# Eight-batch SSM, attention and quantised FFN on one core: when and how the FFN weights are quantised and transposed, and a loop unrolled on SyncE

### What does this kernel compute?

```python
h = tok(...)                                   # (8, 192, 512): kernels of a state-space layer
h = concatenate([h, txt], axis=1)              # (8, 320, 512)
h = h + attn(layernorm(h), Wq, Wk, Wv, Wo, bo) # 32 query heads of 16, 8 key/value heads, 320 tokens
h = h + ffn(layernorm(h), w_gate, w_up, w_down)

def quant_weight(w):                           # gate, up: (2048, 512); down: (512, 2048)
    scale = mean(abs(w)) + 1e-5
    return clip(round(w / scale), -1, 1), scale
def qlinear(x, w):
    wq, ws = quant_weight(w)
    xq, xs = quant_act(x)                      # rows to 8-bit integers
    return einsum('bsi,oi->bso', xq, wq) * xs * ws
ffn = lambda x: qlinear(silu(qlinear(x, w_gate)) * qlinear(x, w_up), w_down)
```

### Which lines change?

The eight gate and up pieces of the prologue become sixteen halves of 128x1024, one for each step of batches 1 to 4: SyncE loads a half, ScalarE rounds it in unit 1, VectorE subtracts and clips in unit 5, and a transposing DMA writes it into `gT` or `uT`, whose layout becomes (128, 4, 16, 128). The down weights' eight halves move from batch 7 to batches 5 to 7. All 24 halves use two staging buffers. TensorE's block transposes of weights and the clips out of PSUM are gone. SyncE's loop over batches is written out for each batch. The order of the moments and of `rest1` in VectorE's prologue changes.

```diff
+        wst = [carve(HALF) for _ in range(2)]
+        wqb = [carve(HALF // 2).bitcast(BF16) for _ in range(2)]
+        DOWN = 16
+        ROUNDS = {(6, 0, 1): 16, (6, 1, 1): 17, (6, 3, 1): 18, (7, 0, 1): 19, (7, 1, 7): 20, (7, 1, 8): 21, (7, 2, 7): 22, (7, 2, 8): 23}
+        QUANTS = {(6, 0, 5): 16, (6, 1, 5): 17, (7, 0, 7): 18, (7, 0, 9): 19, (7, 2, 0): 20, (7, 2, 2): 21, (7, 3, 0): 22, (7, 3, 2): 23}
+        LOADS = {(5, 1): (16,), (5, 2): (17,), (6, 2): (18,), (6, 3): (19,), (7, 1): (20, 21), (7, 2): (22, 23)}
+        TURNS = {(5, 0): (15,), (7, 0): (16, 17), (7, 1): (18, 19), (7, 2): (20, 21), (7, 3): (22, 23)}
...
# SyncE
+                def load_half(n):
+                    if n >= 2:
+                        sp.wait_ge(s_wq, n - 1)
+                    k, r, h = half_at(n)
+                    if n < DOWN:
+                        src = I["w_up" if k else "w_gate"][512 * r + 256 * h:512 * r + 256 * h + 256, :].rearrange("(i p) f -> p i f", p=128)
+                        sp.dma_start(wst[h].rearrange("p (i f) -> p i f", i=2), src).then_inc(s_wl[h], 16)
+                    else:
+                        sp.dma_start(wst[h], I["w_down"][128 * r:128 * r + 128, HALF * h:HALF * h + HALF]).then_inc(s_wl[h], 16)
+                def turn_half(n):
+                    k, r, h = half_at(n)
+                    sp.wait_ge(s_wq, n + 1)
+                    if n == DOWN:
                         wait(sp, c_pj, c_pj.this(NB - 1))
+                    dst = P["uT" if k else "gT"][:, r, 8 * h:8 * h + 8, :] if n < DOWN else dT[h][:, :, 128 * r:128 * r + 128]
+                    sp.dma_start(dst, wqb[h], transpose=True).then_inc(s_wt[h], 16)
...
+                        for n in TURNS.get((b, p), (4 * b + p - 5,) if 1 <= b <= 4 and b + p > 1 else ()):
+                            turn_half(n)
+                        for n in LOADS.get((b, p), (4 * b + p - 3,) if 3 <= 4 * b + p < 19 else ()):
+                            load_half(n)
...
-                batches(sp, step)
+                for b in range(NB):
+                    step(b, b % 2, lambda d: 0 <= b + d < NB)
# TensorE
-                def piece(n):
...
-                    for c in range(4):
-                        for t in range(4):
-                            ins = nc.tensor.transpose(PT[n % 2][:, 512 * c + 128 * t:512 * c + 128 * t + 128],
-                                                      qb[n % 2][:, 512 * t + 128 * c:512 * t + 128 * c + 128], P["identb"][:])
-                            ins = mm(ps[n % 2], xqT[par][:, c, :], P[w][:, c, 512 * n:512 * n + 512], start=(c == 0), stop=(c == 3))
+                            ins = mm(ps[n % 2], xqT[par][:, c, :], P[w][:, n, c::4, :], start=(c == 0), stop=(c == 3))
# ScalarE: load_piece and round_piece leave the prologue
+                            if known is None and unit == 1:
+                                round_half(b * 4 + p - 4, p % 2, 1 - par)
+                            elif (known, p, unit) in ROUNDS:
+                                n = ROUNDS[known, p, unit]
+                                round_half(n, n % 2, 2)
# VectorE: quantise and copy_out leave the prologue
+                            if known is None and unit == 5:
+                                quantise_half(b * 4 + p - 4, p % 2)
+                def quantise_half(n, h):
+                    dve.wait_ge(s_wr, n + 1)
+                    dve.wait_ge(s_wt[h], n * 8 + 16 - 8 * h)
+                    nc.vector.tensor_scalar(wqb[h], wst[h], ROUND, 1.0, ALU.subtract, ALU.min).then_inc(s_wc, 1)
+                    dve.wait_ge(s_wc, n + 1)
+                    nc.vector.tensor_scalar(wqb[h], wqb[h], -1.0, None, ALU.max).then_inc(s_wq, 1)
```

More of the change, by code:

```diff
@@ L504, in attention_phase @@
         MT = OA[0:NT, 384:512]
-        SLOTS = 3
         H0, TX, st = P["H0"], P["TX"], P["st"]
[L507 to L511, removed]
         NTI, HID, HALF = NB * SEQ // 128, 2048, 1024
-        dst_ = [carve(HALF) for _ in range(3)]
+        wst = [carve(HALF) for _ in range(2)]
+        wqb = [carve(HALF // 2).bitcast(BF16) for _ in range(2)]
         bias = carve(L)
-        hqT = [P["room"][:, at[0] - L - 3 * HALF + HALF * i:at[0] - L - 3 * HALF + HALF * (i + 1)].bitcast(BF16)
-               .rearrange("p (k t) -> p k t", k=16) for i in range(2)]
+        hqT = [t.bitcast(BF16).rearrange("p (k t) -> p k t", k=16) for t in wst]
+        DOWN = 16
[3 more added lines that the diff above has]
+        TURNS = {(5, 0): (15,), (7, 0): (16, 17), (7, 1): (18, 19), (7, 2): (20, 21), (7, 3): (22, 23)}
         dT = [qp[:].rearrange("p n s t -> p (n s t)")[:, 0:8 * L].rearrange("p (k f) -> p k f", k=8),
               xw[:, 0:4 * L].bitcast(BF16).rearrange("p (k f) -> p k f", k=8)]
-        dqb = [xw[:, 4 * L + L * i:5 * L + L * i].bitcast(BF16) for i in range(2)]
         p0 = pr[0].rearrange("p k j t -> p (k j t)")
@@ L552, in attention_phase @@
         s_xo = m.sem("norm_rows_stored")
-        s_ld = [m.sem(f"piece_loaded{r}") for r in range(SLOTS)]
         s_tot = m.sem("totals_ready")
@@ L557, in attention_phase @@
         s_inv = m.sem("inverse_scales")
[L558 to L561, removed]
         C = lambda name, n: Count(m, name, n)
@@ L583, in attention_phase @@
         s_bo = m.sem("bias_loaded")
[L584 to L588, removed]
+        s_wl = [m.sem(f"weights_half_loaded{i}") for i in range(2)]
+        s_wr = m.sem("weights_rounded_plus")
+        s_wc = m.sem("weights_clipped_above")
+        s_wq = m.sem("weights_quantised")
+        s_wt = [m.sem("weights_turned0"), m.sem("weights_turned1")]
         ca = [C("norm_rows_loaded0", 16), C("norm_rows_loaded1", 16)]
@@ L619, in batches @@
         def batches(eng, step):
-            step(0, 0, lambda d: 0 <= d < NB)
+            step(0, 0, lambda d: 0 <= d < NB, 0)
             with eng.Fori(0, (NB - 4) // 2) as i:
                 for u in range(2):
-                    step(i * 2 + 1 + u, 1 - u, lambda d: True)
+                    step(i * 2 + 1 + u, 1 - u, lambda d: True, None)
             for b in range(NB - 3, NB):
-                step(b, b % 2, lambda d: 0 <= b + d < NB)
+                step(b, b % 2, lambda d: 0 <= b + d < NB, b)
         def wait_moved(eng, c, b, p, before=0):
@@ L711, in load_outputs, with half_at @@
                     sp.dma_start(aT[par][:, p, :], src[:, :, 0:D, :]).then_inc(c_ol[p % 2].sem, 16)
+                def half_at(n):
+                    if n < DOWN:
+                        return n // 4 % 2, n // 8 * 2 + n % 4 // 2, n % 2
+                    return 2, (n - DOWN) // 2, n % 2
                 def load_half(n):
[L714 to L722, removed]
+                    if n >= 2:
+                        sp.wait_ge(s_wq, n - 1)
+                    k, r, h = half_at(n)
+                    if n < DOWN:
+                        src = I["w_up" if k else "w_gate"][512 * r + 256 * h:512 * r + 256 * h + 256, :].rearrange("(i p) f -> p i f", p=128)
[6 more added lines that the diff above has]
+                    if n == DOWN:
                         wait(sp, c_pj, c_pj.this(NB - 1))
-                    sp.dma_start(dT[h][:, :, 128 * r:128 * r + 128], dqb[n % 2], transpose=True).then_inc(s_dt[n % 2], 16)
+                    dst = P["uT" if k else "gT"][:, r, 8 * h:8 * h + 8, :] if n < DOWN else dT[h][:, :, 128 * r:128 * r + 128]
+                    sp.dma_start(dst, wqb[h], transpose=True).then_inc(s_wt[h], 16)
                 def load_rows(t, par):
@@ L743, in step @@
                         if last and p == 0:
-                            for n in range(3):
-                                load_half(n)
                             sp.dma_start(bias, I["bo"].partition_broadcast(128)).then_inc(s_bo, 16)
@@ L766, in step @@
                             store_outputs(*((b - 1, 3) if p == 0 else (b, p - 1)))
[L767 to L771, removed]
                         if last and p == 3:
@@ L806, in _ @@
                 store_parts(0, 4)
-                batches(sp, step)
+                for q in s_wt:
+                    sp.sem_inc(q, 16)
+                for b in range(NB):
+                    step(b, b % 2, lambda d: 0 <= b + d < NB)
                 load_outputs(NB - 1, 1, 2, True)
@@ L947, in project_out, with step @@
                             ins.then_inc(c_wo.sem, 1)
-                def step(b, par, has):
+                def step(b, par, has, known):
                     for p in range(NP):
@@ L1042, in _ @@
                 for n in range(3):
-                    if n == 2:
-                        piece(0)
                     for c in range(4):
                         project(0, n, c)
-                piece(1)
                 for i in range(3):
                     values(0, i)
-                piece(2)
-                piece(3)
                 for p in range(2):
@@ L1058, in _ @@
                             project(0, 3 + p, unit)
-                        if (p, unit) in ((0, 2), (0, 5), (0, 8), (1, 5)):
```

(99 more changed lines are left out.)

4 lines of the change are left out of this document (removed).

### What does the profiler show before the change?

How to read it: one execution, slowest core, us unless ns; L and a number is a source line. 1 busy time by engine, 2 the same in 40 slices (tenths; PEclk the granted TensorE clock), 3 DMA queues, 4 the chain that set the end, 5 groups by cost and what they waited for, 6 DMA issues and landing times.

```text
span 1025.0 us, 20291 instructions
## 1 busy us (share of the span) xinstructions
PE 898.9 (88%) x6906; PEld 463.5 (45%) x6906; DVE 722.9 (71%) x1544; ACT 600.7 (59%) x879; POOL 206.6 (20%) x272
## 2 busy tenths in 40 slices
PE   2239955799999999999999999998888999999996
PEld 2138834354454453454544544532223554555542
DVE  6876575957576776677775777766456788888872
ACT  6935356556555554555554555545542777777775
POOL 0049512001011111011110111110032233433320
PEclk9559967879899999999999999998799999999998
DMA  5094089624243343343432543427551122212211
GB/s 189 6 364 164 1 270 310 202 59 132 80 146 112 108 139 110 108 146 108 137 114 87 149 131 101 131 84 220 146 169 42 52 83 71 61 61 65 89 42 42
DMA packets 87624, 123.72 MB, mean 121 GB/s; under 512 B 19136, under 2 KB 52736, under 8 KB 87040
## 3 DMA queue, kind: packets, MB, share of 16 engines
q1 hardware_dynamic: 80960, 109.81, 35.6%
q10 hardware_dynamic: 6592, 12.98, 3.8%
HBM read 81.79 MB, written 38.54 MB: 117 GB/s over the span
## 4 chain that ended last, share of the span: by engine, by line
PE 71%; DVE 9%; ACT 3%; issue 2%; DMA 1%; POOL 1%; ACTq 0%; SPq 0%; DVEq 0%; POOLq 0%
PE attention_ST L1069 13%; PE attention_PJ L914 10%; PE attention_R L835 9%; PE attention_ST L855 8%; PE attention_OA L871 7%; PE attention_PJ L942 7%; PE attention_PJ L1085 7%; PE attention_OA L873 4%; DVE attention_mx L1415 3%; PE attention_PJ L922 2%; PE attention_PJ L886 2%; DVE room L1430 1%; PE attention_OA L1077 1%; DMA room<-outs_scratch 1%; PE attention_R L1077 1%
## 5 line engine op out<-in xcount | busy, mean ns | idle before, releaser
L1415 DVE TENSOR_REDUCE attention_mx<-attention_R 128x1 f32<-128x320 f32 x640 | 282.6, 483 | 152.8 <-PE attention_R L835 149.7
L835 PE MATMUL attention_R<-attention_ks,attention_qs 96*128 96x320 bf16 x640 | 155.2, 312 | 25.5 <-DVE attention_mx L1415 17.1
L1179 ACT ACTIVATE attention_pr<-attention_ST 128x640 f32<-128x640 f32 x160 | 112.3, 703 | 108.6 <-PE attention_ST L855 107.3
L1179 ACT ACTIVATE room<-attention_ST 128x640 f32<-128x640 f32 x160 | 112.3, 703 | 101.5 <-PE attention_ST L855 97.1
L855 PE MATMUL attention_ST<-attention_qs,attention_ks 98*128 98x320 bf16 (+1 forms) x768 | 145.7, 310 | 1.9 <-ACT room L1179 1.7
L835 PEld LDWEIGHTS attention_R<-attention_ks,attention_qs 96*128 96x128 bf16 x640 | 55.3, 98 | 151.6 <-DVE attention_mx L1415 83.8
L1340 POOL TENSOR_TENSOR attention_qp<-attention_rr,attention_qp 128x320 bf16<-128x320 f32 x40 | 33.0, 824 | 360.6 <-ACT attention_qp L1154 360.6
L914 PE MATMUL attention_PJ<-attention_xw,wqT 128*128 128x320 f32 x256 | 95.5, 474 | 4.4 <-DVE attention_rr L1408 2.9
L1069 PE MATMUL attention_ST<-gT,room 128*128 128x512 bf16 x320 | 83.2, 383 | 4.1 <-DVE room L1604 3.9
L1069 PE MATMUL attention_ST<-uT,room 128*128 128x512 bf16 x320 | 83.0, 382 | 0.0
L1607 DVE SCALAR_TENSOR_TENSOR attention_pr<-attention_ST,attention_sc,room 128x512 f32<-128x512 f32 x80 | 59.9, 749 | 31.5 <-ACT room L1327 30.1
(11 more groups left out here) (223 smaller groups left out, 1508.0 us busy)
## 6 DMA issues: line engine op xcount, KB each, us to landing
attention_qs<-parts_scratch SPq DMA_DIRECT2D x192, 80.0 KB, 2.7
outs_scratch<-room SPq DMA_DIRECT2D x32, 320.0 KB, 2.5
room<-h_scratch SPq DMA_DIRECT2D x40, 256.0 KB, 3.0
parts_scratch<-attention_qp SPq DMA_DIRECT2D x40, 240.0 KB, 2.3
room<-outs_scratch SPq DMA_DIRECT2D x32, 160.0 KB
attention_aT<-outs_scratch SPq DMA_DIRECT2D x32, 160.0 KB
out_dram<-room SPq DMA_DIRECT2D x20, 256.0 KB, 2.9
room<-in_L_ffn_w_gate_dram SPq DMA_DIRECT2D x4, 1024.0 KB, 8.9
```

Source lines behind the costliest of these rows:

```text
L835: mm(R[:, k, 0:SEQ], qsf[p][0:KR, 128 * t:128 * t + 128], ks[par][0:KR, 2 * p + t // 10, :], start=True, stop=True).then_inc(c_m.sem, 1)
L1179: nc.scalar.activation(pr[p % 2][:, unit // 2, 2 * (unit % 2):2 * (unit % 2) + 2, :], ST[n % 2][:, :, 0:SEQ], ACT.Exp).then_inc(c_e.sem, 1)
L1415: nc.vector.reduce_max(mx[p % 2][:, t:t + 1], R[:, t % 2, 0:SEQ], axis=AX.X).then_inc(c_mr.sem, 1)
```

### How long did it take before?

| what | value |
|---|---|
| median of 3 runs | 1028.17 us |
| profiled execution, its own time | 1026.8 us |
| profiled execution, span | 1025.0 us |
| PE, DVE, ACT, POOL busy | 898.9, 722.9, 600.7, 206.6 us |
| mean granted PE clock | 0.932 of full speed |
| chain that ended last | PE 71%, DVE 9%, ACT 3% |
| q1 (all of SyncE's and ScalarE's transfers but a few) | 80960 packets, 109.81 MB, 35.6% |

### What did the forecast say?

In the prologue no engine was full and a DVE, ACT and PE chain mattered; PE bound batches 1 to 4. Sum: 1028 - 18 + 5 - 2 = 1013 us, range 1003 to 1024.

### Faster or slower?

The kernel now needs 1.2% less time.

The changed kernel takes 1015.22 us (median of 4 runs, 1012.51 to 1016.59), beside 1027.47 us (four runs as well) for the kernel before; the ratio on record is 0.9875, 95% interval 0.9859 to 0.9892, where these two medians would give 0.9881. Its profiled execution spans 1012.3 us, 12.7 us less than the 1025.0 us of before. First the kernel before: prologue, batches 1 to 4, batch 7, and what follows the start of the last SiLU.

A forecast was written before the change was run, and what follows sets the result against it.

The forecast's parts named there:

- The prologue, forecast 18 us: Prologue, 130 to 205 us: roundings and clips (14.2 us) leave, plus 4 us for waits and block transposes; minus 18 us.
- The reloaded megabytes leave the DMA as well, so keys and queries come no later: Prologue: eight reloaded megabytes leave a nearly full DMA (share 0.86), so first key and query parts come no later; no separate size.
- Batches 1 to 4, forecast 5 us: Batches 1 to 4: 16 halves' ACT and DVE bursts now and then hold PE, 0.3 us each; plus 5 us.
- Batch 7, forecast 2 us less: Batch 7: work thins out, PE busy 15.9 of 20 us; half of the down halves leave, giving some 2 us.
- Nothing for the transposing transfers and the unrolled loop: Transposing transfers meet a DMA share of 0.41, issued a step after their data is ready; they and SyncE's unrolling cost nothing.
- The way to a slower kernel: Each of 16 steps: shared-queue transfers delayed, bursts back in full, 37 us against 20 saved, 1045 us; chance of slower 0.08.

### Why was the prediction right?

The main cause of the measured 12.3 us (0.9875, 0.9859 to 0.9892) is that batch 0 starts 15.8 us earlier, since the eight gate and up pieces left the prologue, and that little of their work is paid again in batches 1 to 4, where it went (3.0 us), because TensorE bounds those batches and the other engines have room. Putting back only VectorE's sixteen passes over 128x2048 (about 20 us of its time) moved the start of batch 0 from 189.8 back to 205.0 us, and the kernel took 1029.2 us, as long as the one before.

**The prologue, forecast 18 us, measured 15.8 us.** The step took the roundings and clips that stood in the chain of waits, 14.2 us, and added 4 us for the waits between them and for TensorE's block transposes. The mechanism was right and the term 2.2 us too large. Most of the miss is a new end of the prologue. TensorE's first scores of batch 0 came 17.4 us earlier (187.3 for 204.7 us), near the 18 us. But the first exponential waits for the store of ScalarE's last normalised rows, 3.17 us in the chain, and came 1.6 us later behind the scores than before. With these normalisations back ahead of two copies, as the kernel before had them, that wait was gone, and VectorE's row maxima and TensorE bound. How the 17.4 us divide between the 14.2 and the 4 us was not measured: VectorE's passes put back alone return 15.2 us, with none of the waits for ScalarE and none of the block transposes. So the reading of the chain got the total nearly right, but VectorE's passes alone, without the handing over, were enough to hold nearly all of it.

**"The reloaded megabytes leave the DMA as well, so keys and queries come no later": right, and it mattered more than it was given.** With the eight loads alone put back the stores of the key and query parts landed in 7.5 us and not 2.4 us, batch 0 started at 196.6 us, and the kernel took 1023.4 us. The first row maximum went from 163.8 to 172.0 us; it had stood at 174.3 us before, but it is no measure of the loads, since with VectorE's passes alone and no loads it stood at 174.8 us. So the gain needed the loads to leave as well, though by how much is known only from that kernel, whose loads lay closer together than those of before (14.4 us each to landing for 8.3). ScalarE's roundings alone held batch 0 to 196.1 us (1021.0 us). The three costs lay over each other, and the longest of them alone, VectorE's, brings back nearly the whole time.

**Batches 1 to 4, forecast 5 us, measured 3.0 us.** The estimate was a quarter of each burst at all sixteen halves. Without the halves the same batches take 282.4 us and with them 284.8 us, 2.4 us; but one batch without them ran at a lower clock, and at an equal clock they cost 3.9 us. So the term was less oversized than the 3.0 us say. The wait that is new on TensorE is 2.3 us: four waits of about 0.6 us, one in each batch, where ScalarE's rounding of 1.24 us stands between two copies of the transposed input. The other twelve halves, all of VectorE's clips, and the transfers show no new wait of TensorE; the other 1.6 us stay open. Of the 19.8 us of ScalarE and 17.7 us of VectorE put into these batches, 3 to 4 us came back in the time.

**Batch 7, forecast 2 us less, measured 2.8 us less,** with 0.8 us more in batch 6, which took up some of its halves. Not half of the work left batch 7, as the step had it: of eight halves, four loads, three roundings and two clips left, and all eight transposing transfers stayed.

**Nothing for the transposing transfers and the unrolled loop: right as far as shown.** The DMA share rose from 0.40 to 0.58 in these batches, and none of TensorE's waits that the profile lists there is for a transfer; the transfers were not tried alone. The loop written out alone gave a ratio of 1.0002 (0.9987 to 1.0017).

**The way to a slower kernel,** transfers delayed on a shared queue and every burst paid in full for 37 us, did not come about. Its mechanism exists: it is what the reloaded megabytes did in the prologue, where the DMA share was 0.85 before; with the loads alone put back it was 0.96, and TensorE waited 12.9 us at once for queries. In the batches the share is 0.58, and no such wait stands there.

What no term held: 0.6 us in batch 0 and 1.6 us from the last SiLU on, where the same work ran at a granted clock of 0.77 in place of 0.84. 1013 us was forecast and 1015.2 us measured. That is closer than the terms were, by luck: the gain was put 2.2 us too high and the cost 2.0 us too high, and these two cancel.

### What carries over to other kernels?

Work moved from a stretch in which the engines hand over to each other into one that a single engine bounds can come back at a small part of its price, here 3 to 4 us of 37.5 us of ScalarE and VectorE. Look for the few places where the bounding engine needs the burdened one at once: four of them held 2.3 us here. Whether moving the burst out of these brings that back was not tried. In the stretch it leaves, read how much of it stands in the chain for a first size of the gain, and look for what ends next once it is gone, for that takes a share back. To learn what a removed piece was worth, put its parts back one at a time, and don't add up what they return.

### What did the runs show of the hardware?

Two hardware queues are not two roads. Loads of 1 MB on ScalarE's queue tripled the landing time of 240 KB stores on SyncE's queue (7.5 us and 2.4 us), with a DMA share of 0.96. The Trainium skill, "Trainium Kernel Development and Optimization", section "Key Constraints", says that transfers issued from these queues all run on the same 16 DMA engines and interleave; this trace agrees.

A transposing transfer of a 128x1024 bf16 half (256 KB) lands within 3.1 to 3.5 us for the gate weights and 3.1 to 4.8 us for the up weights (medians 3.3 and 3.2 us), about like a plain one of 256 KB (3.0 us on the page of after), but SyncE is busy issuing it for 1.27 us, beside 0.42 us for a plain one. By an estimate it also loads the DMA engines more per byte. Batches 1 to 4 had a share of 0.58 over 284.8 us with the halves and 0.40 over 282.4 us without, a difference of 52 us of all 16 engines for the fifteen loads and fifteen transposes that are issued in them. If the 7.9 MB of loads ran at 400 GB/s, about the most that the prologue shows at a full share, they take 20 us of it, and a transpose some 2.2 us, an estimate, where 256 KB at that rate would be 0.7 us. The Trainium skill, "Advanced Engine Details and Errata", section "X-Bar Transpose (TRN2)", has transposing transfers as fast as regular ones; the landing time agrees with that. Of the load on the engines that sentence says nothing, and by this estimate it is higher.
